# FFN bias as bf16 parts added by a product with reciprocal rates, GELU from PSUM throughout, the second weight's sums on ScalarE

### What is the reference?

```python
def bitlinear(x, W, b):
    w_scale = clip(mean(abs(W)), EPS)                       # one number for the whole weight
    Wq = clip(round(W / w_scale), -1, 1) * w_scale
    x_scale = clip(max(abs(x), axis=-1), EPS)               # one number per row
    xq = clip(round(x * (QB / x_scale)), -QB - 1, QB) * (x_scale / QB)
    return xq @ Wq.T + b

x = x + cross_attention(layernorm(x), ctx)                  # 1601 keys
x = x + latent_attention(layernorm(x))                      # 16 heads, rotated, causal
x = x + bitlinear(gelu(bitlinear(layernorm(x), W1, b1)), W2, b2)   # 512 -> 2048 -> 512
```

### What was edited?

The bias row is loaded once to nine partitions (three at 0, three at 32, three at 64), 72 KB, and split by VectorE into three bf16 parts whose sum is the bias. GpSimd splits the reciprocal of each row's scale in the same way into `rate_parts`; TensorE turns them, and one bf16 product per bank adds the bias. All four GELUs read PSUM. The absolute sums of W2 are all on ScalarE, and so is the rounding of W2's first quarter, in two halves between GELUs. VectorE takes the copy of the turned rows, and clips three parts of W1 ahead of the residual add. Buffers no longer needed apart share others' space.

```diff
+PARTS, QUAD = 3, 32
-        b2_row = sb("b2_row", [P, D])
-        b1_row = sb("b1_row", [P, F])
+        b1_rest = sb("b1_rest", [PARTS * QUAD, F])
+        b1_parts = sb("b1_parts", [PARTS * QUAD, F], BF16)
+        rate_parts = sb("rate_parts", [P, PARTS, QUAD], BF16)
+        rate_rows = sb("rate_rows", [PARTS * QUAD, P], BF16)
+        qf_t, b2_row = q_t, bv_row
 ...  sync
-                if n == KC - 1:
-                    load(b1_row[:, :], b1_in.to_broadcast([P, F]), "b1_in")
 ...  gpsimd
+            nc.gpsimd.memset(rate_parts[:, :, :], 0.0).then_inc(sem("rate_zero"), 1)
+            nc.gpsimd.memset(b1_rest[:, :], 0.0).then_inc(sem("b1_zero"), 1)
 ...
+            pool.wait_ge(sem("x_rate"), 1)
+            three = x_rate.to_broadcast([P, PARTS]).unsqueeze(2)
+            first, second = rate_parts[:, 0, 0:1], rate_parts[:, 0, 1:2]
+            nc.gpsimd.tensor_scalar(rate_parts[:, :, 0:1], three, 1.0, 0.0, ALU.mult, ALU.add).then_inc(sem("rate_part"), 1)
+            pool.wait_ge(sem("rate_part"), 1)
+            nc.gpsimd.tensor_scalar(rate_parts[:, :, 1:2], three, first, None, ALU.subtract).then_inc(sem("rate_part"), 1)
+            pool.wait_ge(sem("rate_part"), 2)
+            nc.gpsimd.tensor_scalar(rate_parts[:, :, 2:3], three, first, second, ALU.subtract, ALU.subtract).then_inc(sem("rate_part"), 1)
+            for part in range(1, KC):
+                weight_whole(1, part)
             pool.wait_ge(sem("x2n"), 1)
             nc.gpsimd.tensor_tensor(x2[:, :], x2[:, :], b2_row[:, :], ALU.add).then_inc(sem("x2b"), 1)
-            for part in range(1, KC):
-                weight_whole(1, part)
 ...  tensor
-            pe.wait_ge(sem("scale_diag"), 1)
-            bias_over_scale(3)
             (the transposes of x_q, unchanged)
-            weight_mean(1)
-            bias_over_scale(2)
-            pe.wait_ge(sem("tern0"), KC)
+            pe.wait_ge(sem("rate_part"), PARTS)
+            nc.tensor.transpose(banks[4].bitcast(BF16)[0:PARTS * QUAD, 0:P], rate_parts[:, :, :].rearrange("p a c -> p (a c)"),
+                                ident_b[:, :]).then_inc(sem("rate_t"), 1)
+            pe.wait_ge(sem("b1_part"), PARTS)
+            pe.wait_ge(sem("tern0"), KC - 1)
             pe.wait_ge(sem("xqt_out"), 1)
             for n in range(KC):
+                r = slice(n * D, (n + 1) * D)
                 for k in range(KC):
+                    if n == 0 and k == KC - 1:
+                        pe.wait_ge(sem("tern0"), KC)
+                    nc.tensor.matmul(banks[HID_BANKS[n]], xq_t[:, k, :], w1_t[:, k, r], start=(k == 0), stop=False)
+                if n == 0:
+                    pe.wait_ge(sem("rate_rows"), 1)
+                nc.tensor.matmul(banks[HID_BANKS[n]], rate_rows[:, :], b1_parts[:, r], start=False, stop=True).then_inc(sem("hid"), 1)
+                if n == 0:
+                    weight_mean(1)
 ...  scalar, at the start
+            act.wait_ge(sem("b1_zero"), 1)
+            for n in range(PARTS):
+                nc.scalar.dma_start(b1_rest[n * QUAD:n * QUAD + PARTS, :], b1_in.to_broadcast([PARTS, F])).then_inc(sem(f"b1_in{n}"), 16)
 ...  scalar, FFN
-            weight_abs(1, 4, 3 * F, F)
-            copy(flat(xq_t), banks[7].bitcast(BF16)[:, 0:D]).then_inc(sem("xqt_out"), 1)
-            act.wait_ge(sem("w_scale"), 2)
-            nc.scalar.activation(whole[1][:, 0:F], raw[1][:, 0:F], ACT.Copy, scale=w_inv[1]).then_inc(sem("whole1_act"), 1)
-            for n in range(2):
-                act.wait_ge(sem("hid_out"), n + 1)
-                nc.scalar.activation(part, part, ACT.Gelu).then_inc(sem("gelu"), 1)
+            weight_abs(1, 4, 2 * F, F)
+            weight_abs(1, 5, 3 * F, F)
+            act.wait_ge(sem("rate_t"), 1)
+            copy(rate_rows[:, :], banks[4].bitcast(BF16)[0:PARTS * QUAD, 0:P]).then_inc(sem("rate_rows"), 1)
-            for n in range(2, KC):
+            for n in range(KC):
                 act.wait_ge(sem("hid"), n + 1)
                 nc.scalar.activation(hidden[:, n * D:(n + 1) * D], banks[HID_BANKS[n]], ACT.Gelu, scale=x_sc).then_inc(sem("gelu"), 1)
+                if n < 2:
+                    act.wait_ge(sem("w_scale"), 2)
+                    at = slice(n * F // 2, (n + 1) * F // 2)
+                    nc.scalar.activation(whole[1][:, at], raw[1][:, at], ACT.Copy, scale=w_inv[1]).then_inc(sem("whole1_act"), 1)
 ...  vector: b1_part copies the rest to bf16, b1_less subtracts that from the rest
+            for n in range(PARTS):
+                dve.wait_ge(sem(f"b1_in{n}"), 16)
+            dve.wait_ge(sem("b1_zero"), 1)
+            b1_part(0)
+            b1_less(0)
+            b1_part(1)
             row_max(0)
 ...         (b1_less(1) stands after row_max(2), b1_part(2) ahead of the last add_values)
-            for part in range(2):
+            for part in range(KC - 1):
                 between_ones(0, part)
-            dve.wait_ge(sem("w2_in2"), 16)
-            vec.tensor_reduce(abs_sum[1][:, 5:6], raw[1][:, 2 * F:3 * F], AX_X, ALU.add, apply_absolute_value=True).then_inc(sem("abs1_dve"), 1)
 ...         (x_q now comes ahead of x_rec; x_rate = x_rec * w_rate stands in place of scale_diag)
+            dve.wait_ge(sem("xqt"), 1)
+            vec.tensor_copy(xq_t.rearrange("p k q -> p (k q)"), banks[7].bitcast(BF16)[:, 0:D]).then_inc(sem("xqt_out"), 1)
+            between_ones(0, KC - 1)
-            hid_out(0)
-            hid_out(1)
```

More of the change, by code:

```diff
@@ L124, in build @@
         rope_sin = sb("rope_sin", [P, KC, P])
-        qf_t = sb("qf_t", [P, KC, P])
         probs = [sb("probs_even", [P, D]), sb("probs_odd", [P, D])]
@@ L128, in build @@
         v_bd = sb("v_bd", [P, PAIR, H // 2, 2, HD])
-        x_q = sb("x_q", [P, D], BF16)
-        xq_t = sb("xq_t", [P, KC, P], BF16)
         small = sb("small", [P, 184])
@@ L167, in build @@
         gelu_table, exp_table, y2_bias = take(), take(), take()
-        x_peak, x_over, x_limit, w_rate = take(), take(), take(), take()
+        x_peak, x_over, x_limit, w_rate, x_rate = take(), take(), take(), take(), take()
         wq_t = weight_a[:, :].rearrange("p (k n) -> p k n", k=KC)
@@ L186, in build @@
         hq = weight_a[:, 0:F // 2].bitcast(BF16)
-        h_whole, x_whole = hq.bitcast(I16), x_q[:, :].bitcast(I16)
+        h_whole = hq.bitcast(I16)
         hq_t = weight_a[:, F // 2:F].bitcast(BF16).rearrange("p (k q) -> p k q", q=P)
-        scale_diag = xb[:, 0:P]
         q_bk = x1[:, 0:P]
+        x_q = flat(rope_sin)[:, 0:D // 2].bitcast(BF16)
+        xq_t = flat(rope_sin)[:, D // 2:D].bitcast(BF16).rearrange("p (k q) -> p k q", k=KC)
+        qf_t, b2_row = q_t, bv_row
+        x_whole = x_q.bitcast(I16)
         y_t, x1n, x1n_t, ya_t, y2_t, x2n = turned, xn, turned, k_t, q_t, xn
@@ L320, in _ @@
             nc.gpsimd.tensor_scalar(x_limit, ln[2]["rstd"], QB, 1.0 / EPS, ALU.mult, ALU.mult).then_inc(sem("x_limit"), 1)
+            pool.wait_ge(sem("rate_zero"), 1)
+            pool.wait_ge(sem("x_rate"), 1)
[8 more added lines that the diff above has]
+                weight_whole(1, part)
             pool.wait_ge(sem("row_out"), ROWS.index("b2") + 1)
@@ L373, in weight_mean @@
                 pe.wait_ge(sem("ones"), 1)
-                pe.wait_ge(sem(f"abs{n}"), KC + n)
-                if n == 1:
-                    pe.wait_ge(sem("abs1_dve"), 1)
+                pe.wait_ge(sem(f"abs{n}"), KC + 2 * n)
                 nc.tensor.matmul(banks[MEAN_BANKS[n]][:, 0:KC + 2 * n], ones[:, :], abs_sum[n], start=True, stop=True).then_inc(sem("w_sum"), 1)
@@ L600, in _ @@
             keep_warm(6, banks[7])
-            def bias_over_scale(n):
-                nc.tensor.matmul(banks[HID_BANKS[n]], scale_diag, b1_row[:, n * D:(n + 1) * D], start=True, stop=False)
-            pe.wait_ge(sem("b1_in"), 16)
-            pe.wait_ge(sem("scale_diag"), 1)
-            bias_over_scale(3)
             pe.wait_ge(sem("ident_b"), 1)
@@ L616, in _ @@
             mm.then_inc(sem("xqt"), 1)
-            weight_mean(1)
-            bias_over_scale(2)
-            pe.wait_ge(sem("tern0"), KC)
+            pe.wait_ge(sem("rate_part"), PARTS)
[3 more added lines that the diff above has]
+            pe.wait_ge(sem("tern0"), KC - 1)
             pe.wait_ge(sem("xqt_out"), 1)
             for n in range(KC):
+                r = slice(n * D, (n + 1) * D)
                 for k in range(KC):
-                    mm = nc.tensor.matmul(banks[HID_BANKS[n]], xq_t[:, k, :], w1_t[:, k, n * D:(n + 1) * D],
-                                          start=(n < 2 and k == 0), stop=(k == KC - 1))
-                mm.then_inc(sem("hid"), 1)
+                    if n == 0 and k == KC - 1:
[6 more added lines that the diff above has]
+                    weight_mean(1)
             def turn_quarter(n):
@@ L728, in _ @@
             row_out("cpb")
+            act.wait_ge(sem("xb"), 1)
             row_out("b2")
@@ L777, in _ @@
             weight_abs(1, 3, F + F // 2, F // 2)
-            weight_abs(1, 4, 3 * F, F)
```

(51 more changed lines are left out.)

### Where does the old version spend its time?

The page is one execution under the profiler, slowest core; times in us unless marked ns, Lnnn a source line. Parts: engine busy times, 40 slices in busy tenths (PEclk is TensorE's granted clock), DMA queues, the critical chain, the costliest instruction groups (busy, mean ns, idle before and its releaser), DMA issues.

```text
span 113.5 us, 2129 instructions; the slowest of 8 cores (110.3 to 113.5 us)
## 1 busy us (share of the span) xinstructions
PE 100.5 (88%) x725; PEld 70.0 (62%) x725; DVE 50.6 (45%) x128; ACT 44.4 (39%) x79; POOL 22.2 (20%) x22
## 2 busy tenths in 40 slices
PE   3987986799999999999979999599899579999790
PEld 3967981385643433354459985598765479459670
DVE  0320430084423243331630377189462987298932
ACT  1331020073064032010240438897879351593640
POOL 6104000000000000000051000001999060397000
PEclk9999999999999999999999999999999976999999
DMA  2899998999999999999999999999999400000002
GB/s 61 177 265 326 351 318 307 370 340 327 314 342 332 345 343 261 324 405 335 323 323 323 358 369 312 349 332 335 346 300 349 173 9 0 0 0 0 0 6 92
DMA packets 5439, 28.79 MB, mean 254 GB/s; under 512 B 739, under 2 KB 1379, under 8 KB 2998
## 3 DMA queue, kind: packets, MB, share of 16 engines
q1 hardware_dynamic: 5280, 28.65, 76.3%
q10 hardware_dynamic: 150, 0.02, 0.1%
HBM read 28.40 MB, written 0.26 MB: 252 GB/s over the span
## 4 chain that ended last, share of the span: by engine, by line
PE 62%; DMA 13%; DVE 9%; issue 6%; SPq 3%; ACT 2%; POOL 0%; DVEq 0%; ACTq 0%; POOLq 0%
DMA key_area<-in_keys 13%; PE psum L429 10%; PE psum L388 8%; PE psum L336 6%; PE psum L364 6%; PE psum L493 3%; SPq L235 3%; PE psum L594 3%; PE psum L471 3%; PE psum L646 3%; PE psum L401 3%; PE psum L331 2%; PE psum L410 2%; PE psum L604 2%; PE psum L623 2%
## 5 line engine op out<-in xcount | busy, mean ns | idle before, releaser
L364 PE MATMUL psum<-ones 128*128 128x128 f32 x120 | 19.3, 325 | 3.9 <-DVE small L831 2.1
L364 PEld LDWEIGHTS psum<-ones 128*128 128x128 f32 x120 | 18.4, 236 | 6.1 <-issue 5.8
L388 PE MATMUL psum<-key_area,v_t 128*64 128x384 f32 (+2 forms) x64 | 11.8, 505 | 1.9 <-DMA key_area<-in_keys 1.5
L305 POOL TENSOR_SCALAR key_area<-key_area,small 128x2048 int16<-128x2048 f32 x4 | 8.8, 2208 | 19.1 <-DVE small L988 19.1
L299 POOL TENSOR_TENSOR small<-small 128x1 f32<-128x1 f32 x3 | 1.8, 585 | 53.2 <-DVE small L831 53.2
L694 ACT ACTIVATE key_area<-key_area 128x2048 bf16<-128x2048 f32 x4 | 7.6, 1911 | 7.3 <-DMA key_area<-in_w 7.3
L388 PEld LDWEIGHTS psum<-key_area,v_t 128*64 128x64 f32 x64 | 4.4, 136 | 7.7 <-issue 6.9
L694 ACT ACTIVATE val_area<-val_area 128x1024 bf16<-128x1024 f32 (+1 forms) x5 | 6.1, 1225 | 3.6 <-DMA val_area<-in_w 3.3
L841 DVE TENSOR_REDUCE small<-psum 128x1 f32<-128x384 f32 (+2 forms) x4 | 2.3, 575 | 11.2 <-PE psum L388 11.2
L305 POOL TENSOR_SCALAR val_area<-val_area,small 128x2048 int16<-128x2048 f32 x3 | 5.9, 1972 | 4.4 <-DVE small L1041 4.4
L655 ACT ACTIVATE turned<-psum 128x256 f32<-128x256 f32 x6 | 2.0, 382 | 11.6 <-PE psum L331 11.6
(11 more groups left out here) (176 smaller groups left out, 170.7 us busy)
## 6 DMA issues: line engine op xcount, KB each, us to landing
key_area<-in_w SPq DMA_DIRECT2D x4, 1024.0 KB, 27.3
val_area<-in_w SPq DMA_DIRECT2D x4, 1024.0 KB, 33.7
key_area<-in_keys SPq DMA_DIRECT2D x4, 768.0 KB, 19.0
key_area<-in_keys SPq DMA_DIRECT2D x2, 1024.0 KB, 14.1
val_area<-in_vals SPq DMA_DIRECT2D x2, 1024.0 KB, 30.1
val_area<-in_vals SPq DMA_DIRECT2D x1, 1536.0 KB, 31.4
key_area<-in_keys SPq DMA_DIRECT2D x2, 642.0 KB, 23.6
weight_a<-in_wq SPq DMA_DIRECT2D x2, 512.0 KB, 7.5
```

Source lines behind the costliest of these rows:

```text
L305: nc.gpsimd.tensor_scalar(whole[n][:, at], raw[n][:, at], w_inv[n], 0.0, ALU.mult, ALU.add).then_inc(sem(f"whole{n}"), 1)
L364: nc.tensor.matmul(bank[:, 0:P], of[:, :], of[:, :], start=True, stop=True)
L388: mm = nc.tensor.matmul(banks[c % 2][b * T:(b + 1) * T, 0:KEYS[c]], v_t[:, kc, b * T:(b + 1) * T], key(c, kc, b), start=(kc == 0), stop=(k ...
```

### What were the times without the change?

| what | value |
|---|---|
| time, median of 3 runs | 114.54 us (114.39 to 115.2) |
| span of the profiled execution, slowest core (core 3) | 113.5 us |
| spans of the eight cores | 110.3 to 113.5 us |
| mean granted clock: cores 0, 3, 4 / the others | 0.985 / 1.000 |
| busy: PE, DVE, ACT, POOL | 88%, 45%, 39%, 20% |
| chain that ended last: PE, DMA, DVE, ACT, issue | 62%, 13%, 9%, 2%, 6% |
| DMA: moved; load of `b1_row`; `small` from its issue to landing | 28.79 MB; 1024 KB; 6.8 us |

### What happened to the run time?

Run time went up by 3.0%.

The changed kernel takes 117.48 and 117.71 us against 114.47 us before: ratio 1.0301, 95% interval 1.0229 to 1.0373 (the ratio is the middle of the interval; the medians alone give 1.027). Faster was forecast; it is slower. Two further runs of it took 119.8 us with cores at a lower clock, and runs of that kind are left out of the times and ratios from here on, except where all runs of a kernel are given.

What follows compares the result with a forecast made beforehand. The bound was taken as one chain from the projection's sum to the maxima over GELU; its last maximum at about 101.0 instead of 103.64 us saves 2.6: 114.5 - 2.6 = 111.9, put at 112.0 us, range 110.5 to 113.5.

Steps and rivals of the forecast that it cites:

- VectorE's absolute sum delays the residual add, 1.88 us saved: Between projection and residual add: VectorE's 2.29 us absolute sum over part of W2 starts the add 1.88 us late.
- Warm-up at full clock, bias product off the path: TensorE before the transposes: 24 warm-up instructions take about 2.9 us instead of 4.54; the first bias product (1.02 us) leaves.
- Three rate parts on GpSimd, 0.3 us each, product held until 94.2: Before the hidden product: GpSimd's three reciprocal parts, about 0.3 us each, hold it until about 94.2 us, against 98.19 before.
- ScalarE's roundings between the GELUs, last maximum at 101.0: Two 1.05 us halves of W2 between 0.62 us GELUs; last maximum ends at about 101.0 us, against 103.64.
- Four bias products hidden under ScalarE: On TensorE at the hidden product: four bf16 bias products add 0.9 us, hidden under ScalarE.
- The tail is unchanged: After the last maximum over GELU: the tail stays as before, so 2.6 us are saved.
- The bias split fits at the start: VectorE's three new operations, about 4.6 us, fit its 5.65 us idle before the first row maximum if loads land by 17.
- the one way to slower that was named: At the start: bias loads queue behind the keys, land near 24 us, hold the first maximum 6 us; about 118 us.
- 2.6 us off the slowest core are 2.6 us off the time: Whole kernel: the 2.6 us saved come off the time in full, 114.5 to 111.9 us.
- The other rival: Theory B of the experiments: TensorE's lower granted clock behind its new wait for the rates lost the time; no chance given.

### Why was the prediction wrong?

The main cause of the 3% is that the change put three delays on the path of the feed-forward stage: TensorE waits for GpSimd's parts of the rate, ScalarE rounds part of W2 between the GELUs, and VectorE's quantising collides with GpSimd's add. Together they cost 4.50 us on the mean of the eight cores, some 0.4 us of it lower clock (7.30 us for the hidden product's stretch, 6.92 where TensorE was kept busy in its waits), against 1.73 us that the change saved. With all three undone together the kernel took 113.9 us against 114.4, level with before (ratio 0.997, 0.990 to 1.003), and every core needed 21.2 us from the projection's end to the last result, where the changed kernel needs 25.1 on the mean and the one before 22.1. (That run kept only the first bf16 part of the rate; a form with three exact parts and no wait was not tried.)

Point by point:

- **VectorE's absolute sum delays the residual add, 1.88 us saved.** Half right. The sum left the path, but another operation took its place: the third clip of W1, moved ahead of the add, took 2.39 us instead of 0.68 while GpSimd was rounding the fourth part (until 88.1 us on core 2). The add starts 0.74 us behind the projection. The saving was 0.62 us on the mean, since 1.88 was the worst core's; the others had waited 0.3 to 1.9 us.
- **Warm-up at full clock, bias product off the path.** Right for the slowest core: 24 instructions took 2.92 us for 4.54. But only cores 0 and 3 had the low clock there, where TensorE had been idle for 1.99 and 2.07 us (1.73 and less on the others, 0.85 on all after the change). The other six gained 0.7 us, so the mean saving between add and transposes was 1.11 us. What the step left out is that the change opened new idle stretches. In the changed kernel half clock showed up behind them, in the hidden product or the tail, on four of eight cores, 0.8 to 1.5 us each. The Trainium skill, on "TensorE: Matmul & The Clock Gate", section "What's actually happening", says that the array runs at 1.2 or 2.4 GHz by how busy it has been and that the point of change varies between runs. The trace agrees as far as the cores of one execution go: cores 2 and 5 have one program and one idle stretch of 1.96 us, and from 96 to 98 us their granted clocks are 0.58 and 1.00.
- **Three rate parts on GpSimd, 0.3 us each, product held until 94.2.** The first failed step. They took 0.20, 0.83 and 0.40 us, with 0.2 us of signalling before each of the last two and before TensorE, and TensorE stood idle for 1.96 us. From the transposes of x_q to the hidden product it went from 1.47 to 2.77 us; with one of the three operations it was 1.18.
- **ScalarE's roundings between the GELUs, last maximum at 101.0.** The length was nearly right: 6.8 us forecast from the hidden product to the last maximum, 6.97 measured on cores at full clock, against 5.45 before; the late start and the lower clock made it 104.4 on the slowest core. With the weight's mean and the rounding ahead of the GELUs it was 6.06.
- **Four bias products hidden under ScalarE.** Right in this order only. With the roundings taken out from between the GELUs, each bank's 1.08 us on TensorE set the pace.
- **The tail is unchanged.** The second failed step, and the one with the plainest rows. Putting GpSimd's add of the output bias behind its three roundings moved it from an early place onto VectorE's quantising of the GELU result: 2.19 us instead of 0.87 on seven cores, 1.94 on core 7. From the scale of the GELU result to its first clipped quarter it went from 0.71 to 2.00 us; with the add moved ahead it was 0.92, and with the roundings earlier as well 0.71. The Trainium skill, on "SBUF — State Buffer", section "SBUF: two separate sides", calls the pair of ports that VectorE and GpSimd share "an **exclusive lock**, not a bandwidth split". The trace agrees: on core 2 the first of the two operations (0.79 us) ends 0.28 us behind GpSimd's third rounding, and the second (1.48 us) 0.29 us behind GpSimd's add.
- **The bias split fits at the start.** Right to 0.1 us: 4.7 us of work in the idle time, first maximum at 22.47 for 22.58. The small loads were in time, so the one way to slower that was named did not happen. The order on ScalarE was counted in the sum; the order on GpSimd, which cost 1.3 us in the tail, was not weighed.
- **2.6 us off the slowest core are 2.6 us off the time.** Too wide as well. The forecast's own times give 21.2 us from the projection's end to the last result (101.0 - 87.5 to the last maximum, and a tail of 7.75). The kernel with the three places undone had just that on every core, and its time moved by 0.5 us, within the noise. Core 4 of the kernel before shows why: it needed only 20.65 us for this stage and its span was 112.0 us, 1.5 us under the slowest, so no shortening of core 3 could bring more than 1.5 us there.

The other rival, that the lower clock made the change slower, falls as the main cause: with TensorE kept busy in both waits all cores showed full clock in this stage and still needed 24.5 to 24.6 us. The lower clock adds to the slowest core. When the wait for the rates was cut by 1.6 us, half clock moved to the tail and took back 1.3 to 1.7 us on six of eight cores.

Open: the time without lower clock, as the chip on which TensorE was kept busy gave 116.9 to 124.3 us for the kernel before, and how much of the 3% it makes there; the 0.2 us that lie outside the spans; and what each of the three repairs is worth in time, as their intervals overlap.

### What carries over to other kernels?

When an operation of GpSimd changes its place in the queue, look up what VectorE does at its new time, not only whether its result is needed late: 1.3 us were lost to an add whose result had 5 us to spare. Price a chain over another engine by its operations' own rows and a hop before each, and subtract what a change saves from each core, not from the slowest one only. Where TensorE's waits become longer, count a possible half clock behind each of them.

### What did the runs show of the hardware?

GpSimd's three operations on 128x3 elements took 0.20 us (constants), 0.83 (one per-partition operand, one operation) and 0.40 (two of each), the same on all eight cores. They always ran in this order, so whether the operands or the order make the difference is not shown. VectorE's clip of 2048 int16 columns took 0.68 us alone and 2.39 us while GpSimd was rounding; its maxima over float32 (two in 1.28 us, one alone 0.69) were not stretched by GpSimd's roundings of the second weight. TensorE's half clock moved with its idle stretches: in the hidden product behind 1.96 us of waiting (on three of the eight cores that all waited so long), in the tail behind 2.03 us when the first wait was gone, nowhere when both were filled.
